# A fused two-layer transformer block on one core: in the FP4 quantiser of the last feed-forward, the rounding's subtraction moves from VectorE to GpSimd, the block scales get two buffers, and the batch loop is written out

## The chip, the core and the metric

The kernel runs on one core of one Trainium2 chip. The metric is the device time of that core in microseconds (us). Engines are named as the profile names them: PE is TensorE, PEld its weight load, DVE is VectorE, ACT is ScalarE, POOL is GpSimd, SP is SyncE. Each engine executes its own instructions in order and they meet through semaphores.

## The reference, cut to what matters

Two adaLN layers run one after the other over x of 8 batches x 256 tokens x 128 channels: attention and a mixture-of-experts feed-forward (first layer), attention and an FP4 feed-forward (second layer). The last part is what the change touches:

```python
_MID = [0.25, 0.75, 1.25, 1.75, 2.5, 3.5, 5.0]      # midpoints of _GRID = [0, .5, 1, 1.5, 2, 3, 4, 6]
def fp4_quant_dequant(x):                            # blocks of 16 along the last dim
    xb = x.reshape(..., n // 16, 16)
    scale = maximum(max(abs(xb), -1) / 6.0, 1e-12)
    xn = xb / scale
    return _GRID[searchsorted(_MID, abs(xn))] * sign(xn) * scale
def fp4_linear(x, w):
    return einsum('bsk,nk->bsn', fp4_quant_dequant(x), fp4_quant_dequant(w))
gate, y = fp4_linear(h, w_gate), fp4_linear(h, w_up)   # h: normalised x, 128 channels -> 352
x = x + gb * fp4_linear(silu(gate) * y, w_down)        # 352 -> 128
```

## The kernel before, in words

**Stages.** The stages follow one another, each in a block of its own, with all engines meeting at its end: first attention, the expert feed-forward (23 tiles of 256 slots, in `for j in range(NT)`), a combination of the experts' rows that runs beside the second attention, and the FP4 feed-forward `quant_ffn`. The weights of `quant_ffn` are quantised on DVE during the expert stage, one step of the quantiser in each iteration j: `qw1` (gate and up, 128x768) in j = 2 to 9 and its rescaling at j = 18, `qw2` (down, 128x352) in j = 10 to 17 and its rescaling at j = 20. In each iteration j PE does the hidden products `e_H` of tile j+1, two transposes `e_X`, and the output products `e_Y` of tile j. `e_H` of tile j+2 needs the two halves `e_hT..h` and `e_hT..l` that DVE splits at the start of its iteration j.

**The quantiser** (class `Quantiser`) takes eight DVE steps: block maximum (`sc`), its scaling (`sc`), reciprocal (`rs`), product (`v`), exponent mask (`mag`), its scaling (`mag`), sum (`v + mag`), difference (`sum - mag`, into `grid`). Then `rescale` multiplies `grid` by `sc`. There are two quantisers per batch: `qx` for the 128x256 input h, `qu` for the 128x704 product u.

**quant_ffn.** Eight batches pass through a software pipeline that has one slot per batch number b. In slot b, DVE forms u of batch b (`q_u`, out of PSUM), then takes the eight steps of `qx` for batch b+2 and of `qu` for batch b alternately, then `q_yg` of batch b-1. POOL does `q_xm` and `q_h` of batch b+3 (the modulation; `q_h` waits until DVE has made `qx_v`), the rescalings `q_hq` of batch b+2 and `q_uq` of batch b, and adds the result of batch b-1 to x. PE does the gate/up products `q_gu` of batch b+1, the transposes `q_U` and down products `q_Y` of batch b-1 and the transposes `q_X` of batch b+2. ACT normalises, applies silu and empties the transposes. So `q_hq` of batch b+2, at the end of slot b, leads over `q_X` and `q_hqT` to `q_gu`, then silu, `q_uT`, `q_Y` and the next `q_yg`.

**Order.** It is written out by hand in the functions named `slot`; `run` puts batches 1 to 4 into a hardware loop of two trips of two slots and spells out the others. `sc`, `rs`, `v`, `mag`, `sum` and `grid` have one buffer per quantiser. Because `rescale` reads `sc`, step 0 of the next batch waits for the semaphore `done` that `rescale` raises. In this stage POOL and DVE touch the same SBUF arrays; GpSimd has all its operands in SBUF.

Of the kernel before, what the change touches and what calls it, by code (L numbers as in the profile page):

```python
# [5 lines left out]
ALU = mybir.AluOpType  # L6
# [5 lines left out]
AX = mybir.AxisListType.X  # L12

P = 128
C = 128
B = 8
# [1240 lines left out]
def experts(nc, io, m, loads):  # L1257
# [3 lines left out]
    with ExitStack() as ctx:  # L1261
# [125 lines left out]
        def _(dve):  # L1387
# [182 lines left out]
            for j in range(NT):  # L1570
                if j + 2 < NT:
                    split_rows(j + 2)
                if j + NW < NT:
                    held_e[j + NW] = expert_of(j + NW)
                read_y(j, held_e.pop(j))
                if j + NW < NT:
                    low_weights(j + NW, held_e[j + NW])
                    second_weights(j + NW, held_e[j + NW])
                if j == 15:
                    combine_rows(nc, dve, link, m, 0)  # L1580
                if j == 2:
                    dve.wait_ge(loads["q"], 16 * 5)
                if 2 <= j < 10:
                    m["qw1"].step(j - 2, 0, chain_w1, m["wraw1"][:].rearrange("p a k (g j) -> p (a k g) j", j=16))
                if 10 <= j < 18:
                    m["qw2"].step(j - 10, 0, chain_w2, m["wraw2"][:].rearrange("p (g j) -> p g j", j=16))
                if j == 18:
                    m["qw1"].rescale(dve, v, 0, m["wq"][:])
                if j == 20:
                    m["qw2"].rescale(dve, v, 0, m["wdq"][:])  # L1590
                if j == 19:
                    dve.wait_ge(m["s_mix"], 1)
                    first_stats(nc, dve, m, 1)
# [158 lines left out]
class Quantiser:  # L1752
# [2 lines left out]

    STEPS = 7

    def __init__(self, nc, ctx, name, n):  # L1760
        def sb(s, shape):
            return ctx.enter_context(nc.sbuf_tensor(f"{name}_{s}", shape, F32))
        self.nc, self.n = nc, n
        self.sc, self.rs = sb("sc", [P, n // 16]), sb("rs", [P, n // 16])
        self.v, self.mag, self.sum, self.grid = (sb(s, [P, n]) for s in ("v", "mag", "sum", "grid"))
        self.scaled, self.rounded, self.done, self.chain = (ctx.enter_context(nc.semaphore(f"{name}_{s}"))
                                                            for s in ("scaled", "rounded", "quantised", "chain"))

    def step(self, k, i, chain, src3):

        v = self.nc.vector
        blocks = [P, self.n // 16, 16]
        if k > 0:
            chain.meet()
        if k == 0:
            wait(chain.eng, self.done, i)
            chain.mark(v.tensor_reduce(self.sc[:], src3, AX, ALU.max, apply_absolute_value=True))  # L1777
        elif k == 1:
            chain.mark(v.tensor_scalar(self.sc[:], self.sc[:], 1.0 / 6.0, 1e-12, ALU.mult, ALU.max))
        elif k == 2:  # L1780
            chain.mark(v.reciprocal(self.rs[:], self.sc[:]))
        elif k == 3:
            v.scalar_tensor_tensor(self.v[:].rearrange("p (g k) -> p g k", k=16), src3, TIE,  # L1783
                                   self.rs[:].unsqueeze(2).to_broadcast(blocks), ALU.mult, ALU.mult).then_inc(self.scaled, 1)
        elif k == 4:
            chain.eng.wait_ge(self.scaled, i + 1)
            chain.mark(v.tensor_scalar(self.mag[:].bitcast(I32), self.v[:].bitcast(I32), EXPONENT, None, ALU.bitwise_and))  # L1787
        elif k == 5:
            chain.mark(v.tensor_scalar(self.mag[:], self.mag[:], 1.0, ROUND, ALU.max, ALU.mult))  # L1789
        elif k == 6:  # L1790
            chain.mark(v.tensor_tensor(self.sum[:], self.v[:], self.mag[:], ALU.add))  # L1791
        else:
            v.tensor_tensor(self.grid[:], self.sum[:], self.mag[:], ALU.subtract).then_inc(self.rounded, 1)  # L1793

    def rescale(self, eng, v, i, out):

        eng.wait_ge(self.rounded, i + 1)
        v.tensor_tensor(out.rearrange("p (g k) -> p g k", k=16), self.grid[:].rearrange("p (g k) -> p g k", k=16),  # L1798
                        self.sc[:].unsqueeze(2).to_broadcast([P, self.n // 16, 16]), ALU.mult).then_inc(self.done, 1)


def quant_ffn(nc, m, loads, out):
# [4 lines left out]
    with ExitStack() as ctx:  # L1807
# [33 lines left out]
        @block.gpsimd  # L1841
        def _(pool):
            link = m["pool_chain"] = Chain(pool, m["pool_chain"].sem, m["pool_chain"].n)
            link.per_pair = 2 * 1

            def modulate(b):
                first = isinstance(b, int) and b == 0
                if not first:
                    pool.wait_ge(s_xn, b)
                link(nc.gpsimd.tensor_tensor(xm[:], (m["first_xn"] if first else xn)[:], rows[:, 2, b, :].unsqueeze(1).to_broadcast([P, T, C]), ALU.mult))  # L1850
                wait(pool, qx.scaled, b)
                nc.gpsimd.tensor_tensor(h[:], xm[:], rows[:, 1, b, :].unsqueeze(1).to_broadcast([P, T, C]), ALU.add)\
                    .then_inc(s_h, 1)

            def rescale_x(b):
                wait(pool, s_xT, b)
                qx.rescale(pool, nc.gpsimd, b, hq[:])

            def slot(after, k, par):
                b = after - 1  # L1860
                if has(b, 0, B - 3):
                    modulate(b + 3)
                if has(b, 0, B - 2):
                    rescale_x(b + 2)
                if has(b, 0, B):
                    wait(pool, s_uT, b)
                    qu.rescale(pool, nc.gpsimd, b, uq[:])
                if has(b, 1, B + 1):
                    pool.wait_ge(s_yg, b)
                    xt = x[:, bass.ds(T * (b - 1), T), :]  # L1870
                    nc.gpsimd.tensor_tensor(xt, xt, yg[:], ALU.add).then_inc(s_x, 1)
                if isinstance(b, int) and b == 0:
                    ff_rstd(nc, pool, m, B - 1)

            def prologue():
                nc.gpsimd.memset(yg[:], 0.0).then_inc(s_x, 1)
                for b in range(3):
                    modulate(b)
                    if b > 1:
                        rescale_x(b - 1)  # L1880

            run(pool, 1, slot, prologue, [link], -1, 2)

        @block.vector
        def _(dve):
            chain_x = Steps(dve, qx.chain, 2 * 6)
            chain_u = Steps(dve, qu.chain, 2 * 6)
            h3 = h[:].rearrange("p t (g k) -> p (t g) k", k=16)
            u3 = u[:].rearrange("p (g k) -> p g k", k=16)

# [5 lines left out]
            def slot(after, k, par):  # L1896
                b = after - 1
                if has(b, 0, B):

                    dve.wait_ge(s_sg, b + 1)  # L1900
                    wait(dve, qu.scaled, b)
                    nc.vector.tensor_tensor(u[:].rearrange("p (t f) -> p t f", t=T), guv[:, :, 1, 0:FH], sg[:], ALU.mult)\  # L1902
                        .then_inc(s_u, 1)
                if isinstance(b, int) and b == 0:
                    ff_stats(nc, dve, m, B - 1)
                for k in range(8):
                    if has(b, 0, B - 2):
                        step_x(k, b + 2)
                    if has(b, 0, B):
                        if k == 0:  # L1910
                            dve.wait_ge(s_u, b + 1)
                        qu.step(k, b, chain_u, u3)
                if has(b, 1, B + 1):
                    dve.wait_ge(s_y, b)
                    dve.wait_ge(s_x, b)
                    nc.vector.tensor_tensor(yg[:], bankY[:, 0:T * C].rearrange("p (t c) -> p t c", t=T),
                                            rows[:, 3, b - 1, :].unsqueeze(1).to_broadcast([P, T, C]), ALU.mult)\
                        .then_inc(s_yg, 1)

            def prologue():  # L1920
                for b in range(1, 3):
                    for k in range(8):
                        step_x(k, b - 1)
                    if b == 1:
                        qx.rescale(dve, nc.vector, 0, hq[:])

            run(dve, 1, slot, prologue, [chain_x, chain_u], -1, 2)

        @block.scalar
        def _(act):  # L1930
            def normalise(b):
                if not isinstance(b, int):
                    act.wait_ge(m["s_ff_rstd"], B)
                wait(act, s_h, b)
                for t in range(T):
# [36 lines left out]
                silu(0)  # L1972
                move_x(1)

            run(act, 1, slot, prologue, ahead=-1, after=2)

        @block.tensor
        def _(pe):
# [53 lines left out]
                gate_up(0)  # L2032
                turn_x(1)

            run(pe, 1, slot, prologue, ahead=-1, after=2)


def constants(np):
# [63 lines left out]
```

## Time and profile before

| | |
|---|---|
| time, median of 3 runs | 583.12 us (581.64 to 586.63) |
| the profiled execution | 583.64 us, span 582.1 us |
| busy: PE, DVE, ACT, POOL | 72%, 65%, 44%, 52% of the span |
| `quant_ffn`, from its first instruction | 490.5 to 582.1 us of the span |
| start of the `q_yg` ahead of u of batches 2 to 7 | 522.25, 530.35, 539.56, 548.45, 557.33, 564.54 us |

The rows further below are read like this: a timeline row has its start and its duration in us, the engine, the line, the operation, what it writes and reads, and in brackets how long its engine was idle before it and what ended that. Instructions of one engine overlap a little at their ends, so the time that one takes of its engine is the distance to the next one's start. Where an engine's instruction stands there for longer than its kind otherwise does, it waited inside its own duration.

### The profile page before, as it was taken

What the parts mean: (1) busy time and instruction counts of PE and PEld (TensorE: products, weight loads), DVE (VectorE), ACT (ScalarE), POOL (GpSimd) and SP (SyncE); (2) the same over time, 40 slices, a digit from 0 to 9 for tenths busy, and PEclk for the clock granted to TensorE, in tenths of its full rate; (3) what the DMA queues carried; (4) which work ended last, traced back from release to release, by engine and by line L of the source; (5) the groups of instructions that cost most, each with busy time, mean ns of one, the idle gap of its engine ahead of it and who ended that gap; (6) DMA issues with size and microseconds to landing.
All of it is one profiled execution on the core that took longest, in us unless ns stands there. A gap on an engine that the chain in (4) does not pass through costs nothing. (4 is left out here: it accounts for less than half of the span.)

```text
span 582.1 us, 13939 instructions
## 1 busy us (share of the span) xinstructions
PE 417.8 (72%) x5062; PEld 308.1 (53%) x5062; DVE 379.3 (65%) x924; ACT 255.2 (44%) x523; POOL 304.3 (52%) x557
## 2 busy tenths in 40 slices
PE   4666889999762614999996258888888874557664
PEld 4344555666442512999996125555555653334443
DVE  3344576776647696368773026778888772789982
ACT  1133656666531200655653114766676672322220
POOL 2683666675415413766751567476774213364531
PEclk9977999999985555799999566999999996778895
DMA  6685000000004200233351000000000000000000
GB/s 192 264 272 209 3 2 3 0 0 2 3 2 146 72 1 20 67 78 79 85 67 47 18 19 15 7 20 20 21 20 2 2 2 2 0 1 18 19 14 22
DMA packets 22155, 26.69 MB, mean 46 GB/s; under 512 B 3297, under 2 KB 17521, under 8 KB 21713
## 3 DMA queue, kind: packets, MB, share of 16 engines
q1 hardware_dynamic: 18512, 20.54, 10.8%
q0 software_dynamic: 2496, 5.12, 4.2%
q8 instruction: 36, 0.59, 0.4%
q10 hardware_dynamic: 1088, 0.26, 0.2%
q14 instruction: 23, 0.18, 0.1%
HBM read 17.73 MB, written 8.18 MB: 45 GB/s over the span
## 5 line engine op out<-in xcount | busy, mean ns | idle before, releaser
L1358 POOL DMA_INDIRECT e_rows_in<-modulated_rows,e_token_i x46 | 49.1, 1066 | 26.3 <-issue 12.3
L962 DVE TENSOR_REDUCE b_nmax<-b_S 128x4 f32<-128x512 f32 x64 | 43.5, 679 | 21.9 <-PE b_S L1111 21.9
L1039 ACT ACTIVATE b_prob<-b_prob 128x512 f32<-128x512 f32 x64 | 40.5, 633 | 24.7 <-DVE b_prob L964 24.5
L1120 PE MATMUL b_T<-con,b_prob 128*128 128x128 f32 x256 | 42.3, 290 | 11.0 <-ACT b_pT L1025 11.0
L1618 ACT ACTIVATE e_hid<-e_H,b1T 128x256 f32<-128x256 f32 x92 | 36.2, 477 | 30.0 <-PE e_H L1696 30.0
L1025 ACT COPY b_pT<-b_T 128x512 f32<-128x512 f32 x64 | 37.3, 582 | 26.8 <-PE b_T L1120 26.7
L1120 PEld LDWEIGHTS b_T<-con,b_prob 128*128 128x128 f32 x256 | 30.0, 147 | 32.3 <-ACT b_prob L1039 17.1
L451 POOL COPY a_V<-a_vtok 32x128 f32<-32x128 f32 (+1 forms) x128 | 36.6, 286 | 18.8 <-ACT a_gz L638 13.6
L964 DVE TENSOR_TENSOR b_prob<-b_S,b_nmax 128x512 f32<-128x512 f32 x64 | 44.3, 692 | 2.2
L1230 POOL DMA_INDIRECT pair_rows<-expert_rows,place x32 | 33.8, 1056 | 13.9 <-issue 7.0
L667 ACT ACTIVATE a_prob<-a_prob 128x512 f32<-128x512 f32 x48 | 30.3, 631 | 24.5 <-DVE a_prob L533 24.2
L531 DVE TENSOR_REDUCE a_nmax<-a_S 128x8 f32<-128x512 f32 x48 | 32.6, 680 | 9.6 <-PE a_S L770 9.6
L533 DVE TENSOR_TENSOR a_prob<-a_S,a_nmax 128x512 f32<-128x512 f32 x48 | 33.2, 692 | 6.8 <-PE a_T L790 3.4
L657 ACT COPY a_pT<-a_T 128x512 f32<-128x512 f32 x48 | 28.1, 585 | 19.7 <-PE a_T L790 19.0
L1992 PE MATMUL q_gu<-q_wguT,q_hqT 128*128 128x352 f32 x64 | 28.4, 602 | 6.4 <-DVE q_u L1902 4.1
L790 PE MATMUL a_T<-con,a_prob 128*128 128x128 f32 x192 | 30.9, 284 | 2.5 <-ACT a_pT L657 1.4
L1102 PE MATMUL b_S<-maskb,identb 128*128 128x512 bf16 x64 | 24.6, 410 | 6.5 <-DVE b_prob L964 6.4
L1707 PE MATMUL e_Y<-e_w,e_hid 128*128 128x128 f32 x240 | 29.1, 275 | 0.0
L790 PEld LDWEIGHTS a_T<-con,a_prob 128*128 128x128 f32 x192 | 21.7, 143 | 12.6 <-issue 8.0
L1707 PEld LDWEIGHTS e_Y<-e_w,e_hid 128*128 128x128 f32 x240 | 27.9, 192 | 0.0
L908 POOL TENSOR_SCALAR b_Kz<-b_KQ,con 128x256 f32<-128x256 f32 x32 | 15.1, 487 | 20.0 <-ACT b_KQ L1012 19.9
L1992 PEld LDWEIGHTS q_gu<-q_wguT,q_hqT 128*128 128x128 f32 x64 | 15.1, 247 | 16.6 <-ACT q_hqT L1944 8.5
(347 smaller groups left out, 1134.7 us busy)
## 6 DMA issues: line engine op xcount, KB each, us to landing
expert_rows<-e_y SPq DMA_DIRECT2D x23, 128.0 KB, 2.6
rows<-modulation SPq DMA_DIRECT2D x1, 2048.0 KB, 9.5
w<-in_L_ffn_W SPq DMA_DIRECT2D x1, 2048.0 KB, 15.2
expert_rows<-w SPq DMA_DIRECT2D x1, 2048.0 KB, 7.0
gates<-modulation SPq DMA_DIRECT2D x2, 512.0 KB, 4.5
e_rows<-modulation SPq DMA_DIRECT2D x1, 1024.0 KB, 4.6
modulated_rows<-e_hrow SPq DMA_DIRECT2D x2, 512.0 KB, 3.2
out<-x SPq DMA_DIRECT2D x8, 128.0 KB, 1.8
```

Of the source, the lines that this page charges most:

```text
L451: last = nc.gpsimd.tensor_copy(V[par][row:row + W, windows[0]::J, :, 9 * r:9 * r + 8], src[:, 0:len(windows), :, r, :])
L790: last = nc.tensor.transpose(bankT[:, P * i:P * i + P], prob[:, r, P * i:P * i + P], ident)
L962: link(nc.vector.tensor_reduce(mx, s3, AX, ALU.max))
L964: nc.vector.tensor_tensor(prob[:, p, :].rearrange("p (h k) -> p h k", h=4), s3, mx.unsqueeze(2).to_broadcast([P, 4, KW]), ALU.subtract).th ...
L1025: nc.scalar.copy(pT[:, u, :], bankT[:]).then_inc(s_pT, 1)
L1039: nc.scalar.activation(prob[:, k % 4, :], prob[:, k % 4, :], ACT.Exp).then_inc(s_prob, 1)
L1120: last = nc.tensor.transpose(bankT[:, P * i:P * i + P], prob[:, r, P * i:P * i + P], ident)
L1230: nc.gpsimd.indirect_dma_start(m["pair_rows"][:, k, t, :], None, m["row_dram"], bass.IndirectOffsetOnAxis(m["place"][:, k, t:t + 1], 0), b ...
L1358: nc.gpsimd.indirect_dma_start(rows_in[j % NX][:, t, :], None, m["h_dram"], bass.IndirectOffsetOnAxis(token_i[:, 2 * j + t:2 * j + t + 1], 0),
L1618: nc.scalar.activation(hid[j % 2][:, c, :], bankH[2 * (j % 2) + c // 2][:, SLOTS * (c % 2):SLOTS * (c % 2) + SLOTS], ACT.Gelu_apprx_tanh, ...
L1707: last = nc.tensor.matmul(bankY[j % 2][:, C * t:C * t + C], hid[j % 2][:, c, P * t:P * t + P], m["w2"][:, HC * j + c, :] if j < E else w2s ...
L1992: last = nc.tensor.matmul(guv[:, t, a, 0:FH], hqT[:, t, :], wguT[:, a, 0:FH], start=True, stop=True)
```

## The change

Three edits. (1) The eighth step of the quantiser, `grid = sum - mag`, is taken out of `step` and put at the head of `rescale`, behind a wait of its own engine (`link`). In `quant_ffn` `rescale` runs on POOL (but for `qx` of batch 0, on DVE), and for the weights on DVE, so their differences move from j = 9 to j = 18 and from j = 17 to j = 20. (2) `sc` has two buffers by the parity of the batch; the wait for `done` moves from step 0 to step 4, the first that writes `mag`. (3) The slots of batches 1 to 4 are spelled out on all engines, and `normalise` waits for the last statistics only at batch 7.

```diff
@@ expert stage, DVE
-                if 2 <= j < 10:
+                if 2 <= j < 9:
                     m["qw1"].step(j - 2, 0, chain_w1, ...)
-                if 10 <= j < 18:
+                if 10 <= j < 17:
                     m["qw2"].step(j - 10, 0, chain_w2, ...)
                 if j == 18:
-                    m["qw1"].rescale(dve, v, 0, m["wq"][:])
+                    m["qw1"].rescale(link, v, 0, m["wq"][:])
                 if j == 20:
-                    m["qw2"].rescale(dve, v, 0, m["wdq"][:])
+                    m["qw2"].rescale(link, v, 0, m["wdq"][:])
@@ class Quantiser
-        self.sc, self.rs = sb("sc", [P, n // 16]), sb("rs", [P, n // 16])
+        self.sc, self.rs = [sb(f"sc{k}", [P, n // 16]) for k in range(2)], sb("rs", [P, n // 16])
...
+        sc = self.sc[i % 2]
         if k == 0:
-            wait(chain.eng, self.done, i)
-            chain.mark(v.tensor_reduce(self.sc[:], src3, AX, ALU.max, apply_absolute_value=True))
+            chain.mark(v.tensor_reduce(sc[:], src3, AX, ALU.max, apply_absolute_value=True))
...
         elif k == 4:
             chain.eng.wait_ge(self.scaled, i + 1)
+            wait(chain.eng, self.done, i)
             chain.mark(v.tensor_scalar(self.mag[:].bitcast(I32), ..., EXPONENT, None, ALU.bitwise_and))
...
-        elif k == 6:
-            chain.mark(v.tensor_tensor(self.sum[:], self.v[:], self.mag[:], ALU.add))
         else:
-            v.tensor_tensor(self.grid[:], self.sum[:], self.mag[:], ALU.subtract).then_inc(self.rounded, 1)
-
-    def rescale(self, eng, v, i, out):
-
-        eng.wait_ge(self.rounded, i + 1)
+            v.tensor_tensor(self.sum[:], self.v[:], self.mag[:], ALU.add).then_inc(self.rounded, 1)
+
+    def rescale(self, link, v, i, out):
+
+        link.eng.wait_ge(self.rounded, i + 1)
+        link(v.tensor_tensor(self.grid[:], self.sum[:], self.mag[:], ALU.subtract))
         v.tensor_tensor(out..., self.grid[:]...,
-                        self.sc[:]..., ALU.mult).then_inc(self.done, 1)
+                        self.sc[i % 2][:]..., ALU.mult).then_inc(self.done, 1)
@@ quant_ffn
-                qx.rescale(pool, nc.gpsimd, b, hq[:])
+                qx.rescale(link, nc.gpsimd, b, hq[:])
...
-                    qu.rescale(pool, nc.gpsimd, b, uq[:])
+                    qu.rescale(link, nc.gpsimd, b, uq[:])
...
-            run(pool, 1, slot, prologue, [link], -1, 2)
+            spell(pool, 1, slot, prologue, -1, 2)
...
-                for k in range(8):
+                for k in range(7):
...
-            run(dve, 1, slot, prologue, [chain_x, chain_u], -1, 2)
+            spell(dve, 1, slot, prologue, -1, 2)
...
-                if not isinstance(b, int):
+                if b == B - 1:
                     act.wait_ge(m["s_ff_rstd"], B)
...
-            run(act, 1, slot, prologue, ahead=-1, after=2)
+            spell(act, 1, slot, prologue, -1, 2)
...
-            run(pe, 1, slot, prologue, ahead=-1, after=2)
+            spell(pe, 1, slot, prologue, -1, 2)
```

POOL in its slots 5 and 6, before (`q_hq`, `q_uq` are the rescalings, `x` the sum of the batch before, `q_yg` its scaled result):

```order
L1798 TENSOR_TENSOR q_hq<-qx_grid,qx_sc 128x256
L1798 TENSOR_TENSOR q_uq<-qu_grid,qu_sc 128x704
L1871 TENSOR_TENSOR x<-x,q_yg 128x256
L1798 TENSOR_TENSOR q_uq<-qu_grid,qu_sc 128x704
L1871 TENSOR_TENSOR x<-x,q_yg 128x256
```

The same place now:

```order
L1798 TENSOR_TENSOR qx_grid<-qx_sum,qx_mag 128x256
L1799 TENSOR_TENSOR q_hq<-qx_grid,qx_sc 128x256
L1798 TENSOR_TENSOR qu_grid<-qu_sum,qu_mag 128x704
L1799 TENSOR_TENSOR q_uq<-qu_grid,qu_sc 128x704
L1871 TENSOR_TENSOR x<-x,q_yg 128x256
L1798 TENSOR_TENSOR qu_grid<-qu_sum,qu_mag 128x704
L1799 TENSOR_TENSOR q_uq<-qu_grid,qu_sc 128x704
```

Each rescaling on POOL has its difference directly ahead of it.

DVE in iteration 18 of the expert stage (`wq` is the rescaled gate and up weight, `e_hT1h` and `e_hT1l` the halves that PE's `e_H` of tile 20 needs), now:

```order
L1537 COPY e_w<-w 128x512
L1798 TENSOR_TENSOR qw_grid<-qw_sum,qw_mag 128x768
L1799 TENSOR_TENSOR wq<-qw_grid,qw_sc 128x768
L1526 CAST e_hT1h<-e_X 128x256
L1527 TENSOR_TENSOR e_hT1l<-e_X,e_hT1h 128x256
```

Before, the row of `qw_grid` stood nine iterations earlier, and here the copy was followed by `wq` at once.

## Rows read from the trace of the kernel before

**Rows 1.** Timeline, DVE in slot 4: start us, us, engine, line, operation, [idle, releaser]

```profile
539.56 0.42 DVE L1916 TENSOR_TENSOR q_yg<-q_Y,rows 128x256 f32<-128x256 f32 x1
541.50 0.89 DVE L1777 TENSOR_REDUCE qu_sc<-q_u 128x44 f32<-128x704 f32 x1 [0.39 <-POOL q_uq L1798]
542.31 0.49 DVE L1779 TENSOR_SCALAR qx_sc<-qx_sc 128x16 f32<-128x16 f32 x1
...
543.57 0.88 DVE L1783 SCALAR_TENSOR_TENSOR qu_v<-q_u,qu_rs 128x704 f32<-128x704 f32 x1
544.36 0.81 DVE L1787 TENSOR_SCALAR qx_mag<-qx_v 128x256 int32<-128x256 int32 x1
...
546.51 0.88 DVE L1791 TENSOR_TENSOR qu_sum<-qu_v,qu_mag 128x704 f32<-128x704 f32 x1
547.31 0.41 DVE L1793 TENSOR_TENSOR qx_grid<-qx_sum,qx_mag 128x256 f32<-128x256 f32 x1
547.64 0.88 DVE L1793 TENSOR_TENSOR qu_grid<-qu_sum,qu_mag 128x704 f32<-128x704 f32 x1
548.45 0.41 DVE L1916 TENSOR_TENSOR q_yg<-q_Y,rows 128x256 f32<-128x256 f32 x1
```

**Rows 2.** Timeline, POOL: one rescaling of the prologue, then slots 4 and 5

```profile
500.95 0.62 POOL L1798 TENSOR_TENSOR q_hq<-qx_grid,qx_sc 128x256 f32<-128x256 f32 x1 [0.43 <-DVE qx_grid L1793]
...
540.02 1.38 POOL L1798 TENSOR_TENSOR q_uq<-qu_grid,qu_sc 128x704 f32<-128x704 f32 x1
...
542.05 0.72 POOL L1850 TENSOR_TENSOR q_xm<-q_xn,rows 128x256 f32<-128x256 f32 x1
543.90 1.13 POOL L1852 TENSOR_TENSOR q_h<-q_xm,rows 128x256 f32<-128x256 f32 x1 [1.13 <-DVE qx_v L1783]
547.87 1.13 POOL L1798 TENSOR_TENSOR q_hq<-qx_grid,qx_sc 128x256 f32<-128x256 f32 x1 [2.84 <-DVE qx_grid L1793]
```

**Rows 3.** Groups by form, POOL: x count, busy us, mean ns, idle before

```profile
L1352 POOL TENSOR_TENSOR e_hrow<-e_xn,e_rows 128x1024 f32<-128x1024 f32 x2 | 4.8, 2394 | 1.6 <-DVE e_xn L1403 1.4 <-DMA e_b2b<-in_L_ffn_b 0.2
```

**Rows 4.** Timeline, DVE: further starts of a slot's q_yg

```profile
522.25 0.42 DVE L1916 TENSOR_TENSOR q_yg<-q_Y,rows 128x256 f32<-128x256 f32 x1 [1.10 <-PE q_Y L2008]
...
530.35 0.42 DVE L1916 TENSOR_TENSOR q_yg<-q_Y,rows 128x256 f32<-128x256 f32 x1
...
557.33 0.42 DVE L1916 TENSOR_TENSOR q_yg<-q_Y,rows 128x256 f32<-128x256 f32 x1 [0.69 <-PE q_Y L2008]
...
564.54 0.42 DVE L1916 TENSOR_TENSOR q_yg<-q_Y,rows 128x256 f32<-128x256 f32 x1 [0.41 <-PE q_Y L2008]
```

**Rows 5.** Timeline, PE: gate and up products in slots 5 and 6

```profile
549.96 4.13 PE L1992 MATMUL q_gu<-q_wguT,q_hqT 128*128 128x352 f32 x8 [0.46 <-ACT q_hqT L1944]
...
558.70 2.60 PE L1992 MATMUL q_gu<-q_wguT,q_hqT 128*128 128x352 f32 x8 [1.09 <-DVE q_u L1902]
```

**Rows 6.** Busy time by stretch: PE, PEld, DVE, ACT, POOL, granted clock, DMA

```profile
549.96:554.10 4.14, 4.14 (x10) 2.53 (x11) 3.67 (x12) 0.00 (x0) 1.07 (x2) 0.63 0.14 38
558.70:561.30 2.60, 2.60 (x10) 1.70 (x11) 2.39 (x5) 0.00 (x0) 0.45 (x1) 1.00 0.17 50
```

**Rows 7.** Timeline, DVE and POOL: the last batch's difference and rescaling

```profile
570.45 0.89 DVE L1793 TENSOR_TENSOR qu_grid<-qu_sum,qu_mag 128x704 f32<-128x704 f32 x1
571.49 1.38 POOL L1798 TENSOR_TENSOR q_uq<-qu_grid,qu_sc 128x704 f32<-128x704 f32 x1 [5.14 <-DVE qu_grid L1793]
```

**Rows 8.** Timeline, expert stage: PE in iterations 9 and 18, DVE in 18

```profile
273.69 1.95 PE L1707 MATMUL e_Y<-e_w,e_hid 128*128 128x128 f32 x16
275.40 0.37 PE L1696 MATMUL e_H<-e_hT0l,e_w1h 128*128 128x256 f32 x1
...
305.18 1.95 PE L1707 MATMUL e_Y<-e_w,e_hid 128*128 128x128 f32 x16
306.99 0.39 PE L1696 MATMUL e_H<-e_hT1l,e_w1h 128*128 128x256 f32 x1
...
305.18 0.95 DVE L1798 TENSOR_TENSOR wq<-qw_grid,qw_sc 128x768 f32<-128x768 f32 x1
306.05 0.42 DVE L1526 CAST e_hT1h<-e_X 128x256 fp32r<-128x256 f32 x1
```

More of the change, by code:

```diff
@@ L1752 @@
 class Quantiser:
-    STEPS = 7
+    STEPS = 6
     def __init__(self, nc, ctx, name, n):
@@ L1774, in step @@
             chain.meet()
+        sc = self.sc[i % 2]
         if k == 0:
-            wait(chain.eng, self.done, i)
-            chain.mark(v.tensor_reduce(self.sc[:], src3, AX, ALU.max, apply_absolute_value=True))
+            chain.mark(v.tensor_reduce(sc[:], src3, AX, ALU.max, apply_absolute_value=True))
         elif k == 1:
-            chain.mark(v.tensor_scalar(self.sc[:], self.sc[:], 1.0 / 6.0, 1e-12, ALU.mult, ALU.max))
+            chain.mark(v.tensor_scalar(sc[:], sc[:], 1.0 / 6.0, 1e-12, ALU.mult, ALU.max))
         elif k == 2:
-            chain.mark(v.reciprocal(self.rs[:], self.sc[:]))
+            chain.mark(v.reciprocal(self.rs[:], sc[:]))
         elif k == 3:
@@ L1789, in step @@
             chain.mark(v.tensor_scalar(self.mag[:], self.mag[:], 1.0, ROUND, ALU.max, ALU.mult))
-        elif k == 6:
-            chain.mark(v.tensor_tensor(self.sum[:], self.v[:], self.mag[:], ALU.add))
-        else:
-            v.tensor_tensor(self.grid[:], self.sum[:], self.mag[:], ALU.subtract).then_inc(self.rounded, 1)
-    def rescale(self, eng, v, i, out):
-        eng.wait_ge(self.rounded, i + 1)
+        else:
+            v.tensor_tensor(self.sum[:], self.v[:], self.mag[:], ALU.add).then_inc(self.rounded, 1)
+    def rescale(self, link, v, i, out):
+        link.eng.wait_ge(self.rounded, i + 1)
+        link(v.tensor_tensor(self.grid[:], self.sum[:], self.mag[:], ALU.subtract))
         v.tensor_tensor(out.rearrange("p (g k) -> p g k", k=16), self.grid[:].rearrange("p (g k) -> p g k", k=16),
-                        self.sc[:].unsqueeze(2).to_broadcast([P, self.n // 16, 16]), ALU.mult).then_inc(self.done, 1)
+                        self.sc[i % 2][:].unsqueeze(2).to_broadcast([P, self.n // 16, 16]), ALU.mult).then_inc(self.done, 1)
 def quant_ffn(nc, m, loads, out):
@@ L1843, in _ @@
             link = m["pool_chain"] = Chain(pool, m["pool_chain"].sem, m["pool_chain"].n)
-            link.per_pair = 2 * 1
             def modulate(b):
@@ L1880, in prologue @@
                         rescale_x(b - 1)
-            run(pool, 1, slot, prologue, [link], -1, 2)
+            spell(pool, 1, slot, prologue, -1, 2)
         @block.vector
         def _(dve):
-            chain_x = Steps(dve, qx.chain, 2 * 6)
-            chain_u = Steps(dve, qu.chain, 2 * 6)
+            chain_x, chain_u = Steps(dve, qx.chain, 0), Steps(dve, qu.chain, 0)
+            m["dve_chain"] = Chain(dve, m["dve_chain"].sem, m["dve_chain"].n)
             h3 = h[:].rearrange("p t (g k) -> p (t g) k", k=16)
@@ L1921, in prologue @@
                 for b in range(1, 3):
-                    for k in range(8):
+                    for k in range(7):
                         step_x(k, b - 1)
                     if b == 1:
-                        qx.rescale(dve, nc.vector, 0, hq[:])
-            run(dve, 1, slot, prologue, [chain_x, chain_u], -1, 2)
+                        qx.rescale(m["dve_chain"], nc.vector, 0, hq[:])
+            spell(dve, 1, slot, prologue, -1, 2)
         @block.scalar
```

## The prediction, made before the changed kernel ran

> **What bounds the stage now.** I first read the page for the share of each engine, then the timeline of `quant_ffn`, cutting its slots at `q_yg`: slot 4, in which u of batch 4 is made, runs from 539.56 to 548.45, so 8.89 us [rows 1]. DVE looks busy for all of it but 0.39 us, in which `qu_sc` waits for POOL. The question is whether it works or is held up. Three places tell:
>
> - POOL's `q_h` takes 1.13 us from 543.90. DVE's `qu_v` holds from 543.57 until the next start at 544.36, and `q_h` ends 0.67 after that. `qx_mag` is issued at 544.36 and takes 0.81: it ends just behind `q_h` [rows 1, 2].
> - `q_hq` takes 0.62 us with DVE idle and 1.13 when it is issued under `qu_grid`: it ends 0.55 after the start of the next `q_yg`. And during `q_uq` (540.02 to 541.40) `q_yg`, `q_u` and a reduction run freely [rows 1, 2].
> - `qx_sc` of line 1779 takes 0.49 instead of about 0.17: `q_xm` is running, and it ends with it [rows 1, 2].
>
> So a POOL instruction on SBUF and a DVE instruction that either takes two SBUF tensors or is a plain `tensor_scalar` exclude one another, each for its whole length; reductions and instructions with a PSUM operand don't mind. The Trainium skill (SBUF — State Buffer, section "SBUF: two separate sides") says that this shared pair of ports is an exclusive lock and that the loser blocks fully. By that rule, this trace agrees (0.62 against 1.13 us), and moving work between the two engines moves it from one holder of the lock to a slower one.
>
> In slot 4 nearly all time has a holder: POOL for `q_hq`, `q_uq`, x, `q_xm` and `q_h`, about 0.55 + 1.38 + 3 x 0.7; DVE for v, four mags, two sums and two differences, about 4.9. That is 8.9, the slot. **The pair of engines is the bound, not DVE.** PE stands close behind: slots 5 and 6 end with `q_yg` waiting for `q_Y` [rows 4].
>
> **What the change does to a slot.** DVE loses `qx_grid` and `qu_grid`, 547.31 to 548.45, 1.14 us [rows 1]. The early release of step 0 saves nothing by itself: the reduction that it frees needs no lock, and the steps behind it do. POOL gains two subtractions. For 256 elements I take 0.72, as `q_xm` [rows 2]. For 704 there is no row; between 0.72 for 256 and 2.39 for 1024 [rows 2, 3] a straight line gives 0.72 + 448 x 1.67/768 = 1.70. Bounds: 1.38, as `q_uq` whose second operand is small, and 1.96, 704/256 of 0.72. The Trainium skill (GPSIMD Engine Reference, section "Elementwise — side-by-side cycle accounting") has about 2.6 cycles at 1.2 GHz for an element; as an estimate that is 1.53 us, and the sum below would be 0.7 us smaller.
>
> New slot, t = 0 where `sum` ends and `q_yg` starts. POOL: `qx_grid` to 0.66, `q_hq` 0.73 to 1.35, `qu_grid` 1.32 to 3.02, `q_uq` 3.09 to 4.47 (0.07 for each wait on its own result). DVE: `q_yg`, `q_u` and both reductions take 2.27, then the two small scalings squeeze in at 3.0, the reciprocals follow, and v of x stands before the lock at 3.6 until 4.43. From here they alternate: v of x to 4.67, POOL's x to 5.36, v of u to 6.1, `q_xm` to 6.76, `q_h` to 7.5 beside or after one mag. Behind `q_h` DVE needs 2.28 to the end of the sums (545.03 to 547.31 [rows 1, 2]). The slot ends at 9.6 to 9.8; I take **9.7, 0.8 more than now**.
>
> The chain over PE moves by as much: `q_hq` ends at 1.35 instead of 0.55. Where `q_gu` takes 4.13 (granted clock 0.63 of full, so a mixture of 1.2 and 2.4 GHz, after PE had waited for `q_hq`) and not 2.60 (clock 1.00) [rows 5, 6], `q_Y` let `q_yg` start after 8.88 in slot 5 (548.45 to 557.33) [rows 4]; now 9.7.
>
> **The sum**, shift of each `q_yg` against [rows 1, 4]:
>
> - Slot 2 starts at 522.25 behind PE and hence 0.35 earlier, since `q_hq` of batch 2 no longer sits behind a difference of u; but POOL, late from slot 1, takes that back. Start of slot 3: +0.15.
> - Slot 3: 9.21 now, of which some 0.3 are a wait for ACT in the hardware loop, which is gone; 9.8 then: +0.75. Slot 4: +0.8, so +1.55. Slot 5: +0.8 by PE's chain (DVE's own would be 8.5, as `q_xm` and `q_h` are gone): +2.35.
> - Slot 6 is bound by PE's chain from `q_u`, 7.21 before and after: still +2.35.
> - Slot 7, the end: DVE has 0.92 less (570.45 to its end [rows 7]), POOL 1.70 + 0.07 more, all on the path. Also POOL is still at `q_uq` of batch 6 and at x when DVE wants its first locked steps: POOL starts on batch 6 about 1.4 us later than before and has 1.77 more to do; about 0.7. Together +1.55, so +3.9. What follows `q_uq` is unchanged.
> - Expert stage: in iteration 18 DVE now does a 128x768 subtraction ahead of `wq` and the halves for PE. In iteration 18 `e_H` started 1.81 after `e_Y` against 1.71 in iteration 9 [rows 8], so PE already waited 0.1; there is no slack. `wq` delays the next by 0.87 (305.18 to 306.05) [rows 8]; the difference of like size, plus its wait, gives 0.95, and nothing behind hides it: PE's work runs without a gap to the stage's end and the combination waits for its result. Taking it out of iteration 9 returns nothing, since there PE did not wait. **+0.95.** At j = 20 no halves are left to delay: 0.
> - Written-out code: the hardware loop's registers showed no gap on DVE at 530.35 or 548.45 (`q_yg` starts with no wait) [rows 1, 4]: 0 beyond the 0.3 counted. More instructions to fetch: nothing in the trace prices that.
>
> Sum +4.85. Against the profiled execution (583.64) this is 588.5; the median of the runs, 583.12, is 0.52 lower, so 587.9.
>
> **The rivals.**
>
> *A, the forecast, 0.50:* 586.2 to 589.5, by the bounds of the 704-element subtraction (0.3 each way in three to four places) and 0.1 to 0.2 per slot for the order in which the two get the lock.
>
> *B, PE's clock, 0.20:* PE waits longer in every slot, for `q_hq`, and the clock stays low in slots 4 and 6 as well, where it was at full level in 6 [rows 6]. `q_gu` then takes up to 1.5 more (4.13 - 2.60) in slot 6 and slot 4 grows by 0.2: +6.5, 589.7. It decides where PE's idle stretch ahead of `q_gu` grows; for it speaks that the two levels already alternate, against it that PE's work per slot doesn't shrink. A cost of fetching the written-out code would add to this case.
>
> *C, the lock does not bind the new subtraction, 0.20:* this is the other side of the sum, with what the change says on its face. DVE sheds 1.14 and the wait of 0.39 per slot and PE's chain becomes the bound: about 9.2, 7.6 and 8.9 for slots 3 to 5 instead of 9.2, 8.9, 8.9, -1.3; the tail +0.85 (1.77 - 0.92) and the expert stage +0.95 stay. 583.6, no change. Against it: every POOL instruction with two SBUF inputs under a DVE one with two shows the delay.
>
> *D, faster, 0.10:* as C, and PE at full clock in slots 3 and 5 too, 7.6 for each slot, -4.5 + 1.8: 580.4. To beat 1% (577.3) the tail or the expert stage would have to gain as well: 0.03 of the 0.10.
>
> Since 1%, about what a measurement of this kernel can tell from no change, ends at 588.95, a third of A's and B's chance lies above it, most of that B's. Faster 0.03, same 0.68, slower 0.29. The range goes from C's value down a little to B's value up a little: 583.2 to 590.8; D and half of what lies above B are left out.
>
> **What would show it.** POOL's `qu_grid` near 1.70 and `qx_grid` ending 0.66 after the sum of u; `q_yg` to `q_yg` 9.6 to 9.8 in slots 3 and 4; DVE's first locked step behind the reciprocals at 0.8 to 1.1 instead of 0.36; in the expert stage one `e_H` 2.75 after its `e_Y`; from the last sum to the start of `q_U` 3.2 us. If slots 3 to 5 fall below 8.9, the lock is not the bound and C is right. If `q_gu` takes over 4 us in slot 6, it is B.

## The result, and the profile after

The changed kernel takes 587.41 us in the median of 20 runs, the one before 583.49 in 20 runs beside it; the ratio is 1.0069 with a 95% interval of 1.0047 to 1.0090, so it is 0.7% slower, 2.7 to 5.3 us. Forecast were 587.9 us and +4.85 on the profiled execution. That of the changed kernel took 586.22 us with a span of 584.6, against 583.64 and 582.1. This is only 2.5 more because it was 2.36 ahead by the middle of the expert stage, before the change touches anything: the `e_Y` of [rows 8] that started at 273.69 and 305.18 start at 271.33 and 302.83. So stages are compared by distances inside them. From the first `q_xm` of `quant_ffn` (491.00 before, 489.79 after) to the end of the span it is 91.1 us before and 94.8 after, +3.7; iteration 18 of the expert stage has +0.98; 0.17 lie between. The three add to the forecast's +4.85, but the medians differ by 3.9, and the interval allows 2.7 to 5.3: that this one pair of executions meets the forecast to the hundredth is chance.

The timeline of DVE in slot 4, which answers to [rows 1], in its locked steps and the two ends:

```profile
538.46 0.42 DVE L1916 TENSOR_TENSOR q_yg<-q_Y,rows 128x256 f32<-128x256 f32 x1 [0.34 <-PE q_Y L2008]
539.93 0.87 DVE L1778 TENSOR_REDUCE qu_sc<-q_u 128x44 f32<-128x704 f32 x1
540.72 0.34 DVE L1780 TENSOR_SCALAR qx_sc<-qx_sc 128x16 f32<-128x16 f32 x1
...
541.56 1.22 DVE L1784 SCALAR_TENSOR_TENSOR qx_v<-q_h,qx_rs 128x256 f32<-128x256 f32 x1
542.70 1.42 DVE L1784 SCALAR_TENSOR_TENSOR qu_v<-q_u,qu_rs 128x704 f32<-128x704 f32 x1
544.04 0.81 DVE L1789 TENSOR_SCALAR qx_mag<-qx_v 128x256 int32<-128x256 int32 x1
...
545.21 0.81 DVE L1791 TENSOR_SCALAR qx_mag<-qx_mag 128x256 f32<-128x256 f32 x1
...
546.72 0.88 DVE L1793 TENSOR_TENSOR qu_sum<-qu_v,qu_mag 128x704 f32<-128x704 f32 x1
547.52 0.41 DVE L1916 TENSOR_TENSOR q_yg<-q_Y,rows 128x256 f32<-128x256 f32 x1
```

And POOL over the same slot, which answers to [rows 2]:

```profile
537.46 1.24 POOL L1798 TENSOR_TENSOR qx_grid<-qx_sum,qx_mag 128x256 f32<-128x256 f32 x1 [1.06 <-DVE qx_sum L1793]
538.78 0.62 POOL L1799 TENSOR_TENSOR q_hq<-qx_grid,qx_sc 128x256 f32<-128x256 f32 x1
539.36 1.68 POOL L1798 TENSOR_TENSOR qu_grid<-qu_sum,qu_mag 128x704 f32<-128x704 f32 x1
541.12 1.39 POOL L1799 TENSOR_TENSOR q_uq<-qu_grid,qu_sc 128x704 f32<-128x704 f32 x1
542.46 0.91 POOL L1871 TENSOR_TENSOR x<-x,q_yg 128x256 f32<-128x256 f32 x1
543.34 1.37 POOL L1850 TENSOR_TENSOR q_xm<-q_xn,rows 128x256 f32<-128x256 f32 x1
544.78 1.09 POOL L1852 TENSOR_TENSOR q_h<-q_xm,rows 128x256 f32<-128x256 f32 x1
```

Read the two side by side. DVE is "busy" for the whole slot, 9.06 us, but five of its instructions take longer than their kind does with POOL idle (`qx_sc` 0.17, `qx_v` 0.36, `qu_v` 0.88 and `qx_mag` twice 0.28 us): they lose 0.17 behind `qu_grid`, 0.86 behind `q_uq`, 0.54 behind x, 0.53 behind `q_xm`, 0.53 behind `q_h`. That is **2.63 us of standing inside durations**, and 6.43 of work. Before, the slot of 8.89 held 1.24 (0.32, 0.53 and the open wait of 0.39 in [rows 1]) and 7.65 of work. DVE's share fell by 1.2 and its standing rose by 1.4. The same from POOL's side: its x and `q_xm` now take 0.91 and 1.37 instead of 0.72.

The starts of `q_yg` that answer to [rows 4] (the third ends slot 5, in which PE's chain ends last):

```profile
520.81 0.42 DVE L1916 TENSOR_TENSOR q_yg<-q_Y,rows 128x256 f32<-128x256 f32 x1 [3.26 <-PE q_Y L2008]
...
528.59 0.41 DVE L1916 TENSOR_TENSOR q_yg<-q_Y,rows 128x256 f32<-128x256 f32 x1
...
558.55 0.42 DVE L1916 TENSOR_TENSOR q_yg<-q_Y,rows 128x256 f32<-128x256 f32 x1 [2.55 <-PE q_Y L2008]
...
565.76 0.42 DVE L1916 TENSOR_TENSOR q_yg<-q_Y,rows 128x256 f32<-128x256 f32 x1 [1.17 <-PE q_Y L2008]
```

Slots 2 to 6 are 7.78, 9.87, 9.06, 11.03 and 7.21 us, against 8.10, 9.21, 8.89, 8.88 and 7.21. PE in slots 5 and 6 [rows 5], and the busy time and granted clock of slot 5 and of its `q_gu` [rows 6]:

```profile
550.08 5.06 PE L1992 MATMUL q_gu<-q_wguT,q_hqT 128*128 128x352 f32 x8 [0.46 <-ACT q_hqT L1944]
...
559.91 2.61 PE L1992 MATMUL q_gu<-q_wguT,q_hqT 128*128 128x352 f32 x8 [1.19 <-DVE q_u L1902]
```

```profile
547.52:558.55 11.03, 8.21 (x30) 5.37 (x30) 8.48 (x18) 1.98 (x4) 8.29 (x8) 0.69 0.05 13
550.08:555.14 5.06, 5.06 (x9) 2.93 (x10) 5.06 (x12) 0.00 (x0) 2.67 (x3) 0.50 0.10 28
```

In slot 5 all of `q_gu` ran at the lower level, 1.2 GHz (granted 0.50), after PE had stood 2.74 us for `q_hq`; before, it stood 2.21 and got 0.63.

The last batch on DVE and POOL, which answers to [rows 7], and iteration 18 of the expert stage [rows 8]:

```profile
567.94 0.66 DVE L1780 TENSOR_SCALAR qu_sc<-qu_sc 128x44 f32<-128x44 f32 x1
...
572.24 1.67 POOL L1798 TENSOR_TENSOR qu_grid<-qu_sum,qu_mag 128x704 f32<-128x704 f32 x1 [3.68 <-DVE qu_sum L1793]
573.98 1.38 POOL L1799 TENSOR_TENSOR q_uq<-qu_grid,qu_sc 128x704 f32<-128x704 f32 x1
```

```profile
302.83 1.95 PE L1707 MATMUL e_Y<-e_w,e_hid 128*128 128x128 f32 x16
305.62 0.39 PE L1696 MATMUL e_H<-e_hT1l,e_w1h 128*128 128x256 f32 x1 [0.85 <-DVE e_hT1l L1527]
```

`e_H` starts 2.79 after `e_Y` instead of 1.81: PE waits for the halves that now stand behind two 128x768 instructions.

### The profile page after: what moved, and what is told of

It reads as the page before. It is cut to its first block and busy times, and to the rows that moved or that the text cites. A ratio compares the mean times of both kernels' runs of the same rounds, so it can differ in the third digit from the quotient of the medians.

```text
span 584.6 us, 13795 instructions
## 1 busy us (share of the span) xinstructions
PE 419.4 (72%) x5062; PEld 308.1 (53%) x5062; DVE 377.2 (65%) x909; ACT 254.9 (44%) x523; POOL 325.1 (56%) x572
## 5 line engine op out<-in xcount | busy, mean ns | idle before, releaser
L451 POOL COPY a_V<-a_vtok 32x128 f32<-32x128 f32 (+1 forms) x128 | 36.6, 286 | 18.4 <-ACT a_gz L638 13.3
L657 ACT COPY a_pT<-a_T 128x512 f32<-128x512 f32 x48 | 28.1, 585 | 19.5 <-PE a_T L790 18.8
```

Source lines behind the costliest of these rows:

```text
L451: last = nc.gpsimd.tensor_copy(V[par][row:row + W, windows[0]::J, :, 9 * r:9 * r + 8], src[:, 0:len(windows), :, r, :])
```

## The experiments

All ratios are against the kernel before, run beside them; one, weights_back, is compared with the changed kernel too. "Port" in the expectations and below is the lock of the prediction: what VectorE and GpSimd can only hold in turn. A slot whose `q_yg` came late, because it waited for PE, looks short from `q_yg` to `q_yg`, for POOL went on meanwhile. Such a slot is also measured **from last step to last step**: from the start of VectorE's last quantiser step ahead of one `q_yg` to that ahead of the next. Slot 4 before is 8.94 by this measure.

**One part undone: the weights.** The differences of `qw1` and `qw2` go back to iterations 9 and 17.

```diff
+                if j == 9:
+                    m["qw1"].difference(link, v)
...
-                    m["qw1"].rescale(link, v, 0, m["wq"][:])
+                    m["qw1"].scale(v, 0, m["wq"][:])
```

> The changed kernel with the two weights' differences back on VectorE in iterations 9 and 17 of the expert stage; all else as changed. Theory (PE's hidden products wait for the halves behind the longer iteration 18): 0.98 us less than the changed kernel, so about 3.0 above the kernel before; e_H of iteration 18 starts 1.8 us after e_Y, not 2.79. Rival (something later takes the time back): no difference from the changed kernel.

Measured: 585.93 us, ratio 1.0054 (1.0030 to 1.0077). In its trace `e_Y` starts at 303.28 and `e_H` at 305.08, 1.80 apart. The wait is gone, as expected. The ratio is 0.15% (0.9 us) under the changed kernel's, but the two intervals overlap, so the time alone would not show it. The trace does.

**One part alone: the loop written out.** `run` becomes `spell` on the four engines, nothing else.

> The kernel before with nothing but the batches of the last feed-forward spelled out. Theory: the hardware loop costs only what ACT waits in slot 3, so that slot goes from 9.2 to about 8.9 us and the time falls by 0 to 0.5 us. Rival (the straight code costs fetches, or the loop cost more than its rows show): more than 1 us either way.

582.54 us, ratio 0.9985 (0.9963 to 1.0008): no difference that can be told. Slots 3 to 5 are 9.07, 8.82 and 9.03 against 9.21, 8.89 and 8.88. The loop was worth 0.14 in slot 3, where I had given it 0.3, and the straight code costs nothing visible.

**Two parts: two buffers for the scales as well.** The wait for `done` goes to step 4; the differences stay on DVE.

> The kernel before with the batches spelled out, two buffers for the scales and the wait for the rescaling moved to step 4; the differences stay on VectorE. Port theory: the reductions start 0.4 us earlier in a slot but the locked steps behind them don't, so slots stay at 8.8 to 8.9 us and the time is that of the spelled-out kernel. Rival (VectorE itself is the bound): 0.4 us less in each of slots 2 to 5, 1.6 in all.

582.81 us, ratio 0.9986 (0.9955 to 1.0016). Slot 4 is 8.25 from `q_yg` to `q_yg`, but its `q_yg` had waited 0.63 for PE; from last step to last step it is 8.95:

```profile
535.94 0.88 DVE L1794 TENSOR_TENSOR qu_grid<-qu_sum,qu_mag 128x704 f32<-128x704 f32 x1
537.45 0.42 DVE L1916 TENSOR_TENSOR q_yg<-q_Y,rows 128x256 f32<-128x256 f32 x1 [0.63 <-PE q_Y L2008]
...
544.89 0.88 DVE L1794 TENSOR_TENSOR qu_grid<-qu_sum,qu_mag 128x704 f32<-128x704 f32 x1
```

The locked steps don't come closer together: what the port theory expects, and not the rival's 1.6 us. From the first `q_xm` to the end the traces have 91.1 us before, 90.7 in spelled_only and 90.2 here; the times can't tell these apart. So neither the loop nor the buffers cost anything, and **the moved differences are the rise**: the changed kernel's 94.8 is 4.6 above scales_two, beside 1.0 in the expert stage.

**The suspect taken away.** As weights_back, and POOL rescales the sum without any difference.

```diff
-        self.difference(link, v)
         self.scale(v, i, out)        # and scale reads self.sum
```

> As weights_back, and the differences of the last feed-forward are left out altogether (the rescaling takes the sum in their place; the output is not the reference's). Port theory: each slot loses the 0.66 + 1.70 us that the two differences hold the port, so PE's chain bounds it: about 7.6 us at full clock and 9.0 at the lower one, against 9.5 and 9.9; with 1.8 of the last batch's path some 4 to 6 us below weights_back, and 1 to 3 below the kernel before. Rival (GpSimd has room, the differences run beside VectorE): only the 1.8 of the last batch.

573.74 us, ratio 0.9845 (0.9802 to 0.9889): 12 us below weights_back, where I expected 4 to 6. DVE's slot 4 and the granted clock of its slots 3 to 5:

```profile
536.47 0.36 DVE L1786 TENSOR_SCALAR qx_sc<-qx_sc 128x16 f32<-128x16 f32 x1
...
537.33 0.47 DVE L1790 SCALAR_TENSOR_TENSOR qx_v<-q_h,qx_rs 128x256 f32<-128x256 f32 x1
537.72 0.88 DVE L1790 SCALAR_TENSOR_TENSOR qu_v<-q_u,qu_rs 128x704 f32<-128x704 f32 x1
538.52 0.82 DVE L1795 TENSOR_SCALAR qx_mag<-qx_v 128x256 int32<-128x256 int32 x1
```

```profile
526.77:534.22 7.45, 5.30 (x28) 3.76 (x28) 7.45 (x16) 2.65 (x6) 4.82 (x6) 1.00 0.07 20
534.22:541.61 7.39, 5.33 (x28) 3.76 (x28) 7.33 (x18) 2.65 (x6) 5.25 (x6) 1.00 0.06 18
541.61:548.87 7.26, 5.34 (x28) 3.77 (x28) 6.64 (x17) 1.88 (x4) 3.50 (x4) 1.00 0.07 19
```

DVE's work in slot 4 is the same 6.4 as in the changed kernel; the standing is 0.83 (0.19 + 0.11 + 0.53) instead of 2.63, and 0.14 go by until `q_Y` lets the next `q_yg` start. The rival, that only the last batch's 1.8 us would come back, falls. But this run alone does not part the lock from the shorter path: without `qx_grid` on POOL, `q_hq` and with it `q_gu` also start earlier. The size I missed lies in the clock: it is at full level for all of `q_gu` in slots 2 to 6 (2.6 us each time), with PE standing 0.9 us at most for `q_hq`, so PE's chain, which I had at 9.0 in every other slot, shortened too. The numbers that PE multiplies are others in this run as well, so it doesn't prove by itself that the shorter wait keeps the clock up.

**The suspect added where nobody waits for it.** scales_two and this:

```diff
+                    if b < B - 2:
+                        link(nc.gpsimd.tensor_tensor(spare[:], wq[:, 0:T * FH], wq[:, 64:64 + T * FH], ALU.subtract))
```

> scales_two with one more GpSimd instruction in each of slots 0 to 5, behind q_uq: a 128x704 subtraction of two pieces of the constant weights into a spare array that nobody reads. No engine waits for its result; GpSimd is idle for about 4 us of the 8.9 of a slot. Port theory: it holds the port 1.67 us, in which VectorE's small scalings and v stand still, so a slot grows from 8.9 by 1.3 to 1.7 and the time by 5 to 8 us. Rival (GpSimd has room, only dependences count): no change, under 0.5 us.

587.30 us, ratio 1.0066 (1.0032 to 1.0100): by the ratios +4.7 us over scales_two, a little under the 5 to 8 expected. Slots 2 to 5 are 9.37, 9.95, 9.96 and 9.07 against 8.1 to 9.1. POOL's instruction, and DVE's that meets it:

```profile
543.13 1.67 POOL L1870 TENSOR_TENSOR q_spare<-wq 128x704 f32<-128x704 f32 x1
```

```profile
543.52 1.30 DVE L1779 TENSOR_SCALAR qx_sc<-qx_sc 128x16 f32<-128x16 f32 x1
...
545.32 0.56 DVE L1783 SCALAR_TENSOR_TENSOR qx_v<-q_h,qx_rs 128x256 f32<-128x256 f32 x1
545.81 1.41 DVE L1783 SCALAR_TENSOR_TENSOR qu_v<-q_u,qu_rs 128x704 f32<-128x704 f32 x1
```

A scaling of 16 elements takes 1.30 us beside data that it shares nothing with. No semaphore joins the two, and POOL is idle for some 4 us of a slot of scales_two. What the extra instruction pushes back on POOL is not late either: x ends at 545.60 and `q_h` at 547.80, and VectorE wants them at 551.23 and after. This is the plainest proof of the exclusion. A slot bound by it grew from 8.95 to 9.95, by 1.0 and not by 1.3 to 1.7: 0.39 of the 1.67 (543.13 to 543.52) fell into DVE's stretch that needs no port; the other 0.3 is not traced.

**Which of the two differences.** weights_back with that of u back on DVE; that of x stays on POOL.

```diff
-        self.difference(link, v)
+        if self.n != T * FH:
+            self.difference(link, v)
```

> weights_back with the 128x704 difference back on VectorE and only that of x (128x256) left on GpSimd. VectorE's own work per slot is 7.25 us; behind its port-free stretch of 2.3 us (q_yg, q_u, two reductions) GpSimd still has 0.4 of q_uq, then x, q_xm and q_h to do. Port theory, in the form in which a slot is VectorE's own work plus what its instructions stand longer than their kind: 7.25 + 1.8 = 9.0 to 9.2 us where nothing else binds, between 8.9 with both differences on VectorE and 9.5 with both on GpSimd; time 1 to 2 us below weights_back. Rival (each moved difference costs its own length difference, 0.66 - 0.34 and 1.67 - 0.80): 9.2, and the u difference is worth 0.9 of the rise; a slot of 9.4 would show neither.

582.28 us, ratio 0.9985 (0.9959 to 1.0010). The rise is gone; the 704-element difference carries it. Slot 4 is 9.15 from last step to last step (8.64 from a late `q_yg`). The sum of lengths said 9.2, so this doesn't separate the two accounts; the size of the gain, 3.6 us below weights_back's median, is larger than the 1 to 2 that I expected, because the slot with the slowest `q_gu` and the end also fall: 8.93 (slot 5) instead of 10.91 (slot 4 of weights_back) or 11.03 (slot 5 of the changed kernel), and 17.6 from the start of slot 7 instead of 18.4 and 18.8.

**Back to VectorE: five tries for a better kernel.** If the port is the bound and VectorE holds it for less, then POOL's other work should go to VectorE. All five have both differences on VectorE, as scales_two. The first three put `q_hq` there, behind its difference; then `q_uq` of the last two batches as well; then the addition to x as well.

```diff
+                        if k == 7:
+                            rescale_x(b + 2)
...
+                if has(b, B - 2, B):
+                    wait(dve, s_uT, b)
+                    qu.rescale(dve, nc.vector, b, uq[:])
```

> scales_two with the rescaling of x (q_hq, 128x256) moved from GpSimd to VectorE, directly behind its difference. Port theory: it holds the port 0.34 there instead of 0.55 to 0.62, so a slot bound by the port falls by 0.1 to 0.2; PE's chain starts 1.0 us earlier and no longer ends slots 3 and 5. Together 1 to 2 us below the kernel before. Rival (VectorE is the bound): each slot 0.4 longer, 1 to 2 us slower than scales_two.

> As hq_on_ve, and the rescaling of u of the last two batches also on VectorE, where no x steps are left beside it. 0.95 us instead of 1.49 on the path of the last batch: 0.5 us below hq_on_ve. Rival (the path of the last batch is hidden): no difference.

> As hq_tail_on_ve, and the addition to x on VectorE too, behind q_u of the next slot. It holds the port 0.34 instead of 0.66 per slot, and VectorE's own work rises to about 8.3 per slot, so port and VectorE balance: slots near 8.5 us, and the last addition takes 0.4 instead of 0.8. 1 to 2 us below hq_tail_on_ve, some 3 below the kernel before. Rival: VectorE is over its limit and slots go back to 8.9 or more.

583.67 us, 1.0026 (1.0000 to 1.0051); 584.10, 1.0017 (0.9995 to 1.0040); 586.02, 1.0061 (1.0036 to 1.0087). My theory in the form "a slot is the sum of all that hold the port" fell here. In hq_on_ve slots 3 and 4 are 9.10 and 9.11, longer and not shorter, and with the addition to x on VectorE too they are 9.29 and 9.30. Nor did the earlier `q_hq` free PE's chain: `q_gu` now waits 1.6 us for `q_u`, took 5.03 us at the lower level in slot 5 (granted 0.50), and that slot took 10.24. The reason for the longer slots stands in the trace of hq_on_ve:

```profile
537.07 0.42 DVE L1799 TENSOR_TENSOR q_hq<-qx_grid,qx_sc 128x256 f32<-128x256 f32 x1
537.41 0.89 DVE L1794 TENSOR_TENSOR qu_grid<-qu_sum,qu_mag 128x704 f32<-128x704 f32 x1
538.21 0.42 DVE L1914 TENSOR_TENSOR q_yg<-q_Y,rows 128x256 f32<-128x256 f32 x1
538.55 0.88 DVE L1898 TENSOR_TENSOR q_u<-q_gu,q_sg 128x704 f32<-128x704 f32 x1
539.34 0.41 DVE L1777 TENSOR_REDUCE qx_sc<-q_h 128x16 f32<-128x256 f32 x1
539.67 0.88 DVE L1777 TENSOR_REDUCE qu_sc<-q_u 128x44 f32<-128x704 f32 x1
540.46 0.17 DVE L1779 TENSOR_SCALAR qx_sc<-qx_sc 128x16 f32<-128x16 f32 x1
```

From 538.21 to 540.46 VectorE needs no port, and there `q_hq` on POOL had cost little: with it gone from POOL VectorE's standing in slot 4 is 1.04, against 1.24 in the kernel before. On VectorE it costs 0.34 and 0.18 of gap ahead of it. What fits these slots is **VectorE's own work plus the part of POOL's that reaches past this stretch of 2.25 us**. The addition to x, put into the stretch, even met `q_uq` and took 0.76 instead of 0.42.

The tail gained nothing either. From the start of slot 7 to the last `q_yg` it is 13.28 us in hq_tail_on_ve against 13.81 in hq_on_ve, the 0.53 expected; but slot 6 went from 7.21 to 7.70, because the rescaling of batch 6 now stands on VectorE ahead of the `q_yg` that starts slot 7. Over both it is 20.98 against 21.03. The same in tail_on_ve, without `q_hq`:

```profile
556.68 0.42 DVE L1919 TENSOR_TENSOR q_yg<-q_Y,rows 128x256 f32<-128x256 f32 x1 [1.26 <-PE q_Y L2011]
...
563.58 0.89 DVE L1799 TENSOR_TENSOR q_uq<-qu_grid,qu_sc 128x704 f32<-128x704 f32 x1
564.39 0.42 DVE L1919 TENSOR_TENSOR q_yg<-q_Y,rows 128x256 f32<-128x256 f32 x1
...
577.67 0.42 DVE L1919 TENSOR_TENSOR q_yg<-q_Y,rows 128x256 f32<-128x256 f32 x1 [5.17 <-PE q_Y L2011]
```

These are 20.99 us, and 21.03 in scales_two. Only the last batch's own rescaling has its gain; a version that moves that one alone was not run.

tail_on_ve leaves `q_hq` on POOL and moves the tail alone. By the new account only work past the stretch should move, and xh_tail_on_ve moves x and `q_h` behind the stretch:

```diff
+                    if k == 1 and has(b, 2, B + 1):      # x += yg, behind the reductions
...
+                    if k == 3 and has(b, 0, B - 3):      # q_h, behind v
```

> scales_two with the rescaling of u on VectorE for the last two batches alone; q_hq stays on GpSimd. The last path falls from 1.49 to 0.95 us as it did in hq_tail_on_ve: 0.5 us below scales_two, 0.8 to 1.3 below the kernel before. Rival: PE's chain takes it back, no difference from scales_two.

> As tail_on_ve, and the addition to x and q_h on VectorE, both behind the reductions, so that GpSimd keeps q_hq, q_uq and q_xm, which fit nearly whole into VectorE's port-free stretch. A slot is then 7.6 of VectorE's own, 0.68 for the two, and 0.3 of standing: 8.6 us instead of 8.9. Slots that PE's chain ends (3 and 5) gain nothing from it. Time 0.5 to 1 us below tail_on_ve, the last addition included (0.42 instead of 0.72 and a hop). Rival (the port is the sum of all holders, wherever they lie): 8.2 us.

582.60 us, 0.9984 (0.9960 to 1.0008); and 581.97, 0.9986 (0.9959 to 1.0013). Slot 4 of the second is 8.48, but from a `q_yg` that had waited 0.26 for PE. From last step to last step it is 8.82, 0.13 less than in scales_two, where the account said 8.6 and the plain sum 8.2: the account is the nearer of the two and still 0.2 off. `qx_mag` takes 0.28 again. Slots 3 and 5 end with PE's chain at 9.08 as before, and neither time can be told from that of the kernel before. No version here that computes the reference's result beats it.

## Why the prediction was right, step by step

- **The lock** and its direction: right, shown by pool_spare without any dependence, and by VectorE's standing in no_difference (0.83 us in slot 4 instead of 2.63).
- **The 704-element subtraction on POOL**: 1.70 forecast, 1.67 measured; that of 256 ended 0.66 after the start of `q_yg` in slot 5, as forecast.
- **"That is 8.9, the slot"**, the sum of all holders: it matches slot 4 because POOL's `q_hq` and `q_uq` happen to fill VectorE's stretch of 2.25 us. As a rule it is wrong, as hq_on_ve shows (9.1 where the sum gave less than 8.9). The forecast of the changed slot was timed instruction by instruction and did not rest on it.
- **The expert stage**: +0.95 forecast, 0.98 measured, undone by weights_back.
- **A slot bound by the port**: 9.7 forecast. From the last step ahead of `q_yg` to the next such, slots 3 and 4 took 9.46 and 9.48. The turns up to `q_xm` came as forecast within 0.1 us (in slot 4 `q_xm` ended 6.67 after the moment at which `q_yg` could have started, 538.04; 6.76 forecast). The 0.2 lies behind them: I had 2.28 of VectorE's work left when `q_h` ended at 7.5; it ended at 7.8, but two mag steps had passed before or beside it, and only 1.6 were left.
- **"Start of slot 3: +0.15"** failed: against the first `q_xm` it came 0.55 early. Slot 1 gave POOL more room than I took it to have: its sums were done 3.3 us before `q_yg`.
- **"Slot 4: +0.8"** failed: +0.17. In slot 3 PE's chain ended last (9.87; 9.8 forecast), `q_yg` was 0.42 late, and POOL went on meanwhile. I had added a slot bound by PE to one bound by the port as if both started at `q_yg`. These two steps overstated the start of slot 5 by 1.3. And slot 3's 9.8 was right by luck: the port gave 9.46; what ended it was PE's chain, spelled_only's 9.07 and the 0.80 by which `q_X` starts later.
- **"Slot 5: 9.7"** failed the other way, 11.03. It was case B's mechanism, in slot 5 and not in 4 and 6: a full 5.06 us of `q_gu` at 1.2 GHz. The +0.8 that I had for the chain is there to the hundredth (`q_X` starts 1.41 after `q_yg` and not 0.61); the other 1.35 is the slower `q_X`, `q_gu` and `q_U`, which I had left at what they took before. By the start of slot 6 the errors had cancelled: +2.43 against +2.35. The total was right by that much luck. In weights_back, whose code in this stage does the same, the 5.06 falls on slot 4, and the stage takes 94.8 as well.
- **The end**: +1.55 forecast, +1.28 measured: -0.93 + 1.67 + 0.07 nearly as reckoned, and the collision, with x of the batch before alone, cost 0.47 (`qu_sc` 0.66 instead of 0.19) and not 0.7.
- **Slot 3 without the loop's 0.3**: spelled_only gives 0.14 there. And I said of the early reductions that they save nothing by themselves; scales_two bears it out for a slot that the port binds (8.95 against 8.94).
- **The signs**: `e_H` came 2.79 after `e_Y` (2.75 named); DVE's first locked step behind the reciprocals took 1.22 (0.8 to 1.1 named), and the last sum's end to `q_U` 3.3 us (3.2).
- **Slips in the prediction's arithmetic and reading**, none of which moves the outcome: 583.12 + 4.85 is 588.0 and not 587.9; case D's three slots give -4.2 and not -4.5; a third of A's and B's chance is 0.23, where 0.29 is given; and in [rows 1, 2] `q_yg` has ended (539.98) before `q_uq` starts (540.02): it runs beside `q_hq`.

## What to carry to other kernels

VectorE and GpSimd are not two engines where both work on SBUF: before moving work between them, list which VectorE instructions take two SBUF tensors or are plain `tensor_scalar`, and look for durations that are longer than their kind, not for idle time. GpSimd's work is free only beside VectorE's reductions, reciprocals and PSUM reads, and a move is worth VectorE's own time less what then reaches past that stretch. And two bounds that alternate between slots must not be added from the same mark.

## What the runs showed that I had not expected

- TensorE's clock multiplies a shorter slot: in no_difference, with slots of 7.2 to 7.5 us, all of `q_gu` ran at 2.4 GHz (granted 1.00); in the kernels before and after, with slots of mostly 8.9 to 11, those of slots 3 and 5 fell to 0.50 to 0.63 after PE had stood 1.5 to 2.7 us for `q_hq`. The four slots 2 to 5 took 29.3 us there, 35.1 before and 37.7 after.
- A VectorE instruction on 128x16 elements can take 1.30 us and counts as busy all the while.
- Moving the last two batches' rescaling gained 0.53 us in slot 7 and lost 0.49 in slot 6.
